# PV moved directly in front of the score products in an attention unit

### What does this kernel compute?

```python
xn = layernorm(x)
q, k, v = xn @ Wq + bq, xn @ Wk + bk, xn @ Wv + bv   # 32 heads, 8 KV heads, D = 64
q, k = rope(q), rope(k)
s = q @ k.T / 8                     # causal, window of 256 keys
p = softmax(concat([s, sink]))[..., :-1]
attn = (p @ v) @ Wo + bo
qlin = lambda a, w: (quant8(a) @ ternary(w).T) * scales
ffn = qlin(silu(qlin(xn, w_gate)) * qlin(xn, w_up), w_down)
y = x + attn + ffn
```

### What does the change do?

A turn had scores, share, PV, share, transposes, share. It now has a first share of at most 40 ticks (ten products of 512 columns), PV, scores, the rest of the turn's share, and the transposes. The total share of a turn is the same: 24 ticks for each job of the block, which was three times 8. The orders on ScalarE, VectorE and GpSimd are unchanged.

```diff
@@ -1116,22 +1116,22 @@
                     rope(True)
                     scores(ns)
                 continue
-            if ns is not None:
-                scores(ns)
             n, stop_at = 0, 0
             if U is not None:
                 own = bj[U // 128, (U % 128) // 8]
                 if own:
-                    n, stop_at = 8 * len(own), own[-1] + 1
-            fill(n, stop_at, False)
+                    n, stop_at = 24 * len(own), own[-1] + 1
+            n1 = min(n, 40)
+            fill(n1, stop_at, False)
             if jend.get(G - 1):
                 rope(True)
             if pu is not None:
                 avs(pu)
-            fill(n, stop_at, False)
+            if ns is not None:
+                scores(ns)
+            fill(n - n1, stop_at, False)
             if U is not None:
                 transp(U)
-            fill(n, stop_at, False)
```

### What does the profiler show before the change?

The page is one execution under the profiler, slowest core; times in us unless marked ns, Lnnn a source line. Parts: engine busy times, 40 slices in busy tenths (PEclk is TensorE's granted clock), DMA queues, the critical chain, the costliest instruction groups (busy, mean ns, idle before and its releaser), DMA issues.

```text
span 5389.7 us, 85966 instructions; the slowest of 8 cores (5373.1 to 5389.7 us)
## 1 busy us (share of the span) xinstructions
PE 5046.0 (94%) x31274; PEld 2531.6 (47%) x31708; DVE 2451.0 (45%) x3674; ACT 1821.3 (34%) x3174; POOL 843.1 (16%) x694
## 2 busy tenths in 40 slices
PE   5699998999999869999599999999999998999999
PEld 3455555556555424444244444444444444444444
DVE  7566666556666642222233343434334345432321
ACT  6545555445545531100133333333333344000000
POOL 3244444344444400000000000000000000000000
PEclk8899999999999979999799999999999999999999
DMA  5644444533334356545543444444344457533331
GB/s 169 152 125 126 125 127 130 186 100 127 117 116 126 105 195 227 179 164 181 179 129 124 141 131 133 139 128 144 119 145 126 139 174 244 170 122 111 121 114 55
DMA packets 438563, 763.23 MB, mean 142 GB/s; under 512 B 157058, under 2 KB 288515, under 8 KB 420739
## 3 DMA queue, kind: packets, MB, share of 16 engines
q1 hardware_dynamic: 428932, 690.59, 41.5%
q0 software_dynamic: 9216, 67.11, 3.6%
HBM read 623.38 MB, written 134.22 MB: 141 GB/s over the span
## 4 chain that ended last, share of the span: by engine, by line
PE 82%; ACT 4%; DVE 4%; DMA 4%; issue 4%; POOL 0%; SPq 0%; ACTq 0%; DVEq 0%; POOLq 0%
PE pf L1779 31%; PE pf L1803 16%; PE pfq L979 11%; PE p L1245 4%; PE p L1246 4%; PE p L1247 4%; PE pP L1101 3%; PE pfq L969 3%; PE pP L1079 2%; PE pS L1061 2%; PE pfq L941 1%; DVE ptL L580 1%; ACT pb L796 1%; DMA xnl_sp<-stl 1%; DMA stg<-Wo 1%
## 5 line engine op out<-in xcount | busy, mean ns | idle before, releaser
L1779 PE MATMUL pf<-xqf,w 128*128 128x512 bf16 x8028 | 1769.2, 380 | 19.5 <-DVE mB L1608 10.6
L1779 PEld LDWEIGHTS pf<-xqf,w 128*128 128x128 fp8e4 x8192 | 803.4, 98 | 983.6 <-issue 23.8
L886 POOL TENSOR_SCALAR pb<-pb,smt 128x384 f32<-128x384 f32 (+2 forms) x512 | 628.7, 1240 | 860.2 <-DVE smt L604 860.1
L1592 DVE TENSOR_TENSOR za<-pf,xsB 128x512 f32<-128x512 f32 x256 | 176.9, 691 | 956.3 <-PE pf L1779 918.8
L1718 ACT ACTIVATE za<-za,smf 128x512 f32<-128x512 f32 x256 | 184.7, 722 | 1103.4 <-DVE za L1592 1103.3
L979 PE MATMUL pfq<-xnl,wH 128*128 128x512 bf16 x1262 | 480.8, 381 | 25.9 <-issue 18.8
L979 PE MATMUL pfq<-xnh,wL 128*128 128x512 bf16 x1265 | 481.2, 380 | 2.0 <-issue 1.6
L1803 PE MATMUL pf<-wdB,zqT 128*128 128x512 fp8e4 x2048 | 447.2, 381 | 0.0
L1803 PE MATMUL pf<-wdA,zqT 128*128 128x512 fp8e4 x2048 | 444.8, 379 | 1.2 <-DVE mB L1608 1.2
L979 PE MATMUL pfq<-xnh,wH 128*128 128x512 bf16 x1105 | 421.3, 381 | 6.9 <-DVE wL L509 3.3
L1245 PE MATMUL p<-woh_s,osb_h 128*128 128x512 bf16 x1003 | 384.1, 383 | 23.6 <-DVE wol_s L1260 22.5
(11 more groups left out here) (167 smaller groups left out, 6484.8 us busy)
## 6 DMA issues: line engine op xcount, KB each, us to landing
wsb<-wg_r SPq DMA_DIRECT2D x128, 512.0 KB, 4.5
wsb<-wu_r SPq DMA_DIRECT2D x128, 512.0 KB, 4.3
stg<-wd_r POOLq DMA_DIRECT2D x64, 1024.0 KB, 7.1
ring<-wg_r SPq DMA_DIRECT2D x128, 512.0 KB, 4.6
ring<-wu_r SPq DMA_DIRECT2D x128, 512.0 KB, 4.5
ring<-wd_r SPq DMA_DIRECT2D x128, 512.0 KB, 5.4
zt_sp<-za SPq DMA_DIRECT2D x256, 256.0 KB, 2.4
ring<-zt_sp SPq DMA_DIRECT2D x128, 512.0 KB, 6.3
```

The lines of the kernel that those rows point to most:

```text
L886: eng.tensor_scalar(out=pb[U % 2][:, sl], in0=pb[U % 2][:, sl], scalar1=smt[U % 2][:, 4 + hd:5 + hd], scalar2=None, op0=OP.mult).then_inc( ...
L1779: ins = eng.matmul(acc[:], w8[:, o:o + 128], xqf[:, (s * 16 + kt) * 512:(s * 16 + kt + 1) * 512], start=(kt == 0), stop=(kt == 15))
```

### How fast was the old version?

| | |
|---|---|
| runs of the kernel before, us | 5516.22, 6245.06, 5395.92 |
| profiled execution, its own time, us | 5391.3 |
| its span, us | 5389.7 |
| TensorE busy | 5046.0 us, 94% |
| VectorE busy | 2451.0 us, 45% |
| ScalarE busy | 1821.3 us, 34% |
| GpSimd busy | 843.1 us, 16% |
| core spans, us | 5373.1 to 5389.7 |

### Faster or slower?

Slower: a run takes 7.4% more time than it did.

The changed kernel takes 5791.5 to 5798.0 us where the kernel before takes 5391 to 5396 us; the ratio is 1.0737, 95% interval [1.0712, 1.0763]. (In the other runs of either kernel, of 5516 to 6531 us, the cores of one die or of both ran at a lower granted clock; the comparison leaves those out.) The direction was forecast, with 5575 us and a range of 5400 to 5720 us, so the loss is more than twice the size expected and the time lies above the range.

The account below looks back on a forecast made before the run. The prediction took TensorE to bound attention before (6.67 us a unit) and a loop over one turn to delay PV after; 150 + 56 - 25, about +180 us on 5391 us, gave 5575 us, range 5400 to 5720.

Parts of the forecast that it names:

- The loop: Attention, one turn: scores, row maximum, exponentials, copy, subtraction, PV and handovers sum to 6.0 us, TensorE's turn about 6.2.
- What the loop carries on top: Weight-sum passes, conversions and rotary steps on ScalarE or VectorE delay PV: 0.8 us a turn, 150 us over about 190 turns.
- Blocks with fewer jobs: Attention blocks with two jobs or none: TensorE's turn under 5 us, so about 56 turns lose 1 us each.
- The gain: On TensorE in attention, one switch of product kind fewer gives back 0.1 us in 256 turns, 25 us.
- a pause of 0.16 us behind PV: TensorE's pause per attention unit, 3.5 us in the stretch; it vanishes in the opposite case, which gives about 5330 us.

### Why the prediction had the cause right and the size wrong

The main cause of the 407 us is the order PV, then scores in one turn. It makes each turn's scores wait for a subtraction that itself stands behind the exponentials of the scores one turn earlier. With this order alone changed and the projection shares in thirds as before, the last PV of attention started 351 us later than in the kernel before. With the scores alone put back at the front of the turn and the new shares kept, the kernel took 5426.9 us, 0.65% over the kernel before. The new shares cost the rest: 54 us with PV in front of the scores, 36 us with the scores in front.

**The loop was sized right.** The prediction added scores, row maximum, two exponentials, copy, subtraction and PV to 6.0 us. In one turn of the trace after, it is 5.98 us from the start of the copy (1621.87 us) to the end of the exponentials (1627.85 us).

**What the loop carries on top was mis-sized.** This is the step that failed. The prediction put a loss of 0.8 us on an average turn of a block with three projection jobs, for weight-sum passes, weight conversions and rotary steps. Measured from the starts of the copy, such a turn went from 6.50 to 8.03 us, 1.53 us more, and over 191 turns that is 294 us instead of 150.

The passes stand behind the exponentials and ahead of the copy on ScalarE, and ahead of the subtraction on VectorE; in an order fixed by the program nothing may pass them. In the turn named above, one weight-sum pass puts 1.03 us between the exponentials and the next copy. On the mean of 190 such turns in the trace after, the copy starts 1.09 us after the exponentials, the subtraction 0.76 us after the copy (0.11 us in the turn named above), with VectorE at work on its passes until then, and PV 0.51 us after the subtraction (0.14 us there). That is about 2 us on top of the loop. TensorE's own work could hide little of it: such a turn took 6.50 us before, half a microsecond more than the loop.

The estimate of 0.8 us came without a sum, and the trace before had rows for one. These passes in thirty turns, from 1300 to 1500 us, stand beside sixteen weight sums of 17.0 us in all on ScalarE:

```profile
L713 ACT ACTIVATE wH<-wst 128x1024 bf16<-128x1024 f32 x12 | 12.7, 1060 | 0.0
...
L637 DVE TENSOR_REDUCE wsum<-wsb 128x1 f32<-128x1024 f32 x16 | 19.4, 1213 | 0.0
L509 DVE SCALAR_TENSOR_TENSOR wL<-wst,wH 128x1024 bf16<-128x1024 f32 x12 | 15.2, 1268 | 3.1 <-ACT wH L713 3.1
```

Weight sums and conversions alone make 0.99 us a turn on ScalarE and 1.15 us on VectorE, and the loop goes through both engines. With both kinds moved ahead of the exponentials, into time in which both engines only waited, the span was 5518.5 us, 278 us less than with the change; with the weight sums alone moved it was 114 us less, with the conversions alone 160 us less.

The Trainium skill ("TensorE: Matmul & The Clock Gate", the section "Architectural detail: the array is 16× 32×32, not 1× 128×128") states that ScalarE and VectorE take their instructions strictly first in, first out. The trace agrees: the copy behind the turn named above starts at 1628.88 us, when the weight-sum pass that was put ahead of it is done, though the transposes that it reads had ended at 1627.88 us.

**Two terms were missing.** Both are part of the turns measured above. First, the share ahead of PV now opens a turn with ten products, and where these begin a new job they need weight halves that VectorE converts behind its part of the loop: TensorE waited 116.5 us for them where it had waited 4.5 us. With the conversions moved ahead this wait was gone. Second, TensorE's clock fell. Its busy time on the same products grew by 86 us, at a granted clock of 0.94 over the stage where it had been 0.99: the clock stood at the lower of its two levels for 236 us of the stage, against 41 us before. One such place, by the windows of the kernel after, where TensorE had waited 3.42 us for weight halves up to 1601.71 us:

```profile
1592.00:1600.00 8.00, 5.15 (x54) 2.93 (x51) 4.30 (x9) 2.89 (x8) 2.89 (x4) 1.00 0.00 0
1600.00:1606.80 6.80, 5.09 (x12) 1.98 (x12) 3.26 (x3) 2.41 (x5) 2.31 (x2) 0.53 0.46 157
```

In the second stretch the granted clock (0.53) is close to the lower level, 1.2 GHz, and the products behind the wait start 0.43 us apart:

```profile
1602.09 0.63 PE L979 MATMUL pfq<-xnl,wH 128*128 128x512 bf16 x1
...
1602.52 0.63 PE L979 MATMUL pfq<-xnh,wL 128*128 128x512 bf16 x1
...
1602.95 0.63 PE L979 MATMUL pfq<-xnh,wH 128*128 128x512 bf16 x1
```

At the upper level they start 0.216 us apart. The Trainium skill ("TensorE: Matmul & The Clock Gate", the section "Wait — 56ns, not 53.3ns?") gives 426.7 and 215.7 ns for products of 512 columns at the two levels, and the trace agrees. The slow products are a consequence of the waits: with the passes moved, the same products in the same order were busy 1564.6 us instead of 1646.3 us.

**Blocks with fewer jobs** were sized too low as well. About 56 turns were to lose 1 us each; 48 turns with two jobs went from 5.76 to 7.50 us, 84 us in all, and 15 turns with one job or none lost 28 us.

**The gain was not seen.** The prediction took 25 us off for one switch of product kind fewer, and named a pause of 0.16 us behind PV as what might be won. That pause was a missing record in the trace of before: its list holds 14616 products for 14817 weight loads over the stage, the one of after 14811 products, and the "issue" pauses are gone from the list after. The 25 us were not tried alone, and no run shows them.

**What stays open** is the cost of the new shares. With the scores in front they cost 36 us, and TensorE waited 30.9 us for weight halves instead of 4.5 us; with PV in front they cost 54 us, and it waited 116.5 us for them instead of 43.5 us. That this is the early demand of ten products is likely but was not tried alone.

### What carries over to other kernels?

Before two steps of a software pipeline are put next to each other, follow the chain of results through every engine's fixed order and count over how many turns it closes: here, by the order of the program, it went from two turns to one at equal work, and the time rose by 7.4%. If a loop closes over one turn and is as long as the turn, the instructions placed inside it lengthen the turn, also on engines that are busy a third of the time; add them up from the rows, or move them to where the engine waits for the loop. Compare variants by the stage that was changed as well as by the whole span: two spans 6 us apart hid 54 us in attention here, since the stages behind it had taken 60 us longer in one of them. The same work ahead of the exponentials instead of behind them gave back 278 of 407 us.

### What did the hardware show that was not expected?

Waits of a few microseconds cost more than their own length. The waits of TensorE grew by 327 us, and the products around them were slower by 86 us more, about a quarter on top, since the granted clock fell to its lower level around waits such as the one of 3.42 us. The prediction counted on waits of about a microsecond and put nothing on the clock.
